# Projections placed behind the down product, and five score banks in the steps without maxima

## What was changed

In blocks n >= 3 of the first stage the q, k and v projections of block n - 2, with their splits and copies, move from behind the third hidden chunk to right behind the down product of block n - 1, ahead of the second hidden chunk; the transposes that they need move ahead of the down product, and the early maxima and the statistics move by a place. In the tail's steps z = 1 to 7 the scores may use five banks, the two of `ps_a[1]` with the three; from z = 1 on, both rounds of probability products stand behind all four scores. The warm-up at the start has 18 products instead of 22.

```diff
-WARM_UP = 22
+WARM_UP = 18
...
-def plan_score(u, s, k):
-    i = GH * (STEPS * u + s) + k
-    return i % 3, i - 2
...
+def plan_scores():
+    plan, used = {}, [0] * 5
+    for u in range(2 * GROUPS):
+        for s in range(STEPS):
+            z = tail_step(u >= LAST - 1, u % 2, s)
+            for k in range(GH):
+                banks = range(5) if z is not None and 1 <= z < XT_STEP + LEAD - 1 else range(3)
+                bank = min(banks, key=lambda b: used[b])
+                plan[u, s, k] = bank, used[bank]
+                used[bank] = GH * (STEPS * u + s) + k + 1
+    return plan, used[3:]
...
-        score_banks = [ps_b[0], ps_b[1], ps_m]
+        score_banks = [ps_b[0][:, :], ps_b[1][:, :], ps_m[:, :], ps_a[1][:, 0, :], ps_a[1][:, 1, :]]
+        scores, lent_free = plan_scores()
...
     # ScalarE, first stage
                 silu_chunk(n, 0, pairs[gate_pair(n, 0)][0])
                 if n >= 2:
                     copy_xT(2, n - 2)
+                if n >= 3:
+                    split_upper(n - 2)
+                    if n < NBLK - 1:
+                        copy_xT(1, n + 1)
+                    copy_v(n - 2)
                 silu_chunk(n, 1, pairs[gate_pair(n, 1)][0])
...
     # VectorE, first stage
+                if n >= 3:
+                    split_lower(n - 2)
+                    early_max(n, 1)
                 if n >= 1:
                     second_stats(n - 1)
                 gated(n, n % 2, 1, pairs[gate_pair(n, 1)][1])
-                early_max(n, 1)
+                early_max(n, 2)
                 gated(n, n % 2, 2, pairs[gate_pair(n, 2)][1])
-                early_max(n, 2)
+                early_max(n, 3)
...
     # TensorE, transposes of the last stage
+                if stage == 3 and n < 2:
+                    pe.wait_ge(exp_done, lent_free[n])
...
     # TensorE, first stage
                 hidden(n, n, 0, pairs[gate_pair(n, 0)])
                 if n != FIRST_EARLY:
                     early_max(n, 0)
+                if n >= 3:
+                    transpose_xn(2, n - 2)
+                    pe.wait_ge(v_copied, n - 2)
                 if n >= 1:
-                    if n >= 3:
-                        pe.wait_ge(v_copied, n - 2)
                     down(n - 1, n - 1)
                 if n == FIRST_EARLY:
                     early_max(n, 0)
-                if n >= 2:
-                    transpose_xn(2, n - 2)
+                if n == 2:
+                    transpose_xn(2, 0)
                 if n >= 3:
+                    pe.wait_ge(xT_copied, T_INDEX[2, n - 2] + 1)
                     pe.wait_ge(lower_done, 2 * (n - 2))
+                    project_qk(n - 2)
+                    if n < NBLK - 1:
+                        transpose_xn(1, n + 1)
+                    early_max(n, 1)
+                    pe.wait_ge(res_done, n)
+                    project_v(n - 2)
+                    pe.wait_ge(lower_done, 2 * (n - 1))
                 elif n > 0:
                     pe.wait_ge(silu_done, CH * n)
                     pe.wait_ge(hid_done, CH * n)
                 hidden(n, n, 1, pairs[gate_pair(n, 1)])
-                early_max(n, 1)
-                if n < NBLK - 1:
+                early_max(n, 2)
+                if n < 3:
                     transpose_xn(1, n + 1)
                 pe.wait_ge(silu_done, CH * n + 1)
                 pe.wait_ge(hid_done, CH * n + 1)
                 hidden(n, n, 2, pairs[gate_pair(n, 2)])
-                early_max(n, 2)
-                if n >= 2:
+                early_max(n, 3)
+                if n == 2:
...
     # TensorE, scores
-                bank, free = plan_score(u, s, k)
+                bank, free = scores[u, s, k]
                 if free > 0:
                     pe.wait_ge(exp_done, free)
+                elif bank >= 3:
+                    pe.wait_ge(max_done, 2 * STEPS * 2 * GROUPS)
...
     # TensorE, a step of attention
                             scores_b(u, c, half, s, k)
-                            if k == 1:
+                            if k == 1 and (z is None or z == 0):
                                 pv_behind(u, g, c, s, 0)
-                        pv_behind(u, g, c, s, 1)
+                        if z is None or z == 0:
+                            pv_behind(u, g, c, s, 1)
+                        else:
+                            pv_whole(u, s)
                         if z in PROJ_STEPS:
                             project(PROJ_STEPS.index(z))
```

More of the change, by code:

```diff
@@ L101, in step_order @@
     return LONE_ORDER if u == LAST or u == LAST - 1 and s >= STEPS - LEAD else ORDER
-def plan_score(u, s, k):
-    i = GH * (STEPS * u + s) + k
-    return i % 3, i - 2
-def past(count):
-    return not isinstance(count, int) or count > 0
 def tail_step(last, half, s):
@@ L118, in tail_step, with past @@
     return z if last and z >= 0 else None
+def plan_scores():
[9 more added lines that the diff above has]
+    return plan, used[3:]
+def past(count):
+    return not isinstance(count, int) or count > 0
 def macaron(nc, x_in, wqkv_t, qk_b, v_b, wo_t, out_b, wg_t, wu_t, wd_t, out):
@@ L562, in _ @@
                     act.wait_ge(attn_w_loaded, 16 * 5)
-                if n >= 2:
-                    split_upper(n - 2)
-                    copy_v(n - 2)
+                    split_upper(0)
+                    copy_v(0)
             for n in (NBLK - 2, NBLK - 1):
@@ L588, in unit @@
                             act.wait_ge(pv_done, g - 1)
-                        act.activation(probs[:, s % 2, h, :], score_banks[plan_score(u, s, k)[0]][:, :], ACT.Exp,
+                        act.activation(probs[:, s % 2, h, :], score_banks[scores[u, s, k][0]], ACT.Exp,
                                        scale=SCALE_QK).then_inc(exp_done, 1)
@@ L729, in _ @@
                     dve.wait_ge(attn_w_loaded, 16 * 5)
-                if n >= 2:
-                    split_lower(n - 2)
-                early_max(n, 3)
+                if n == 2:
+                    split_lower(0)
             lead_max(len(EARLY_MAX))
@@ L929, in first_ffn @@
                 hidden(n, n, 2, pairs[gate_pair(n, 2)])
-                early_max(n, 2)
-                if n >= 2:
-                    pe.wait_ge(xT_copied, T_INDEX[2, n - 2] + 1)
+                early_max(n, 3)
+                if n == 2:
+                    pe.wait_ge(xT_copied, T_INDEX[2, 0] + 1)
                     pe.wait_ge(silu_done, CH * n + 2)
                     pe.wait_ge(hid_done, CH * n + 2)
-                    if n == 2:
-                        pe.wait_ge(attn_w_loaded, 16 * 5)
-                    project_qk(n - 2)
+                    pe.wait_ge(attn_w_loaded, 16 * 5)
+                    project_qk(0)
                     pe.wait_ge(res_done, n)
-                    project_v(n - 2)
-                early_max(n, 3)
+                    project_v(0)
             pe.wait_ge(consts_set, 1)
@@ L971, in scores_b @@
                 rows = head_rows(j, ALL_ROWS)
-                pe.matmul(score_banks[bank][:, :], k_stack[rows, c, a, s * P:(s + 1) * P],
+                pe.matmul(score_banks[bank], k_stack[rows, c, a, s * P:(s + 1) * P],
                           q_stack[rows, c, half, a, :],
@@ L992, in pv, with pv_whole @@
                     mm.then_inc(pv_done, 1)
+            def pv_whole(u, s):
+                before = STEPS * u + s - 1
+                for part in range(2):
+                    pv(before // STEPS, before // STEPS // 2, None, before % STEPS, part)
             def pv_behind(u, g, c, s, part):
@@ L1002, in pv_behind @@
                 elif part == 0:
-                    for both in range(2):
-                        pv(u - 1, (u - 1) // 2, c, STEPS - 1, both)
+                    pv_whole(u, s)
             def last_qk(n):
```

## What the kernel has to compute

```python
def _L0_ffn_ref(x, w_gate, w_up, w_down):      # weights dequantized by 1/127
    h = jax.nn.silu(jnp.einsum('bsd,hd->bsh', x, wg)) * jnp.einsum('bsd,hd->bsh', x, wu)
    return jnp.einsum('bsh,dh->bsd', h, wd)    # hidden size 384

def _L0_attn_ref(x, qkv_w, qkv_b, out_w, out_b):
    ...
    scores = jnp.einsum('bnhd,bmhd->bhnm', q, k) / jnp.sqrt(jnp.float32(HEAD_DIM))
    attn = jax.nn.softmax(scores, axis=-1)
    out = jnp.einsum('bhnm,bmhd->bnhd', attn, v).reshape(b, n, EMBED)
    return jnp.einsum('bne,fe->bnf', out, out_w) + out_b

x = x + 0.5 * _L0_ffn_ref(_layernorm(x, axis=-1), ...)
x = x + _L0_attn_ref(_layernorm(x, axis=-1), ...)
x = x + 0.5 * _L0_ffn_ref(_layernorm(x, axis=-1), ...)
```

## Baseline

| what | value |
|---|---|
| time, median of 3 runs | 832.07 us (832.05 to 832.25) |
| the profiled execution, its own time | 833.28 us |
| its span | 831.5 us |
| TensorE busy | 820.8 us (99%) |
| VectorE busy | 728.1 us (88%) |
| ScalarE busy | 625.1 us (75%) |
| granted TensorE clock | 1.00 in every slice |
| exponential of 128x512 (L589) | 596 ns each |
| score product of 33 or 35 rows by 512 columns, start to end | 442 to 446 ns each |
| gated product of 128x512 on VectorE (L651) | 690 ns each |
| TensorE, VectorE, ScalarE busy in 150 to 700 us | 548.08, 542.43, 490.08 us of 550 |
| the same in 740 to 760 us | 20.00, 9.86, 15.00 us of 20 |
| the same in 75 to 90 us | 15.00, 11.30, 5.05 us of 15 |

### Its profile

One profiled execution on the slowest core, in us unless ns is written; L12 is line 12 of the kernel. 1 busy time (PEld: TensorE's weight loads), 2 busy tenths in 40 slices (PEclk: granted clock), 3 DMA queues, 4 the chain that ended last, 5 costly groups with the idle time before them and its releaser, 6 DMA issues.

```text
span 831.5 us, 17361 instructions
## 1 busy us (share of the span) xinstructions
PE 820.8 (99%) x7032; PEld 351.1 (42%) x7032; DVE 728.1 (88%) x888; ACT 625.1 (75%) x1140; POOL 108.3 (13%) x202
## 2 busy tenths in 40 slices
PE   8999999999999999999999999999999999999998
PEld 6665553333333333333333333333333333344666
DVE  4676789999999999999999999999999999944453
ACT  2342338889888888888888888988888888876222
POOL 4854421000000020000000200000002000002200
PEclk9999999999999999999999999999999999999999
DMA  5125242111112121202021302111112200001111
GB/s 153 54 68 192 74 163 81 42 42 40 39 30 52 40 58 45 53 16 54 15 56 43 83 18 51 32 37 43 38 48 78 53 16 3 16 3 43 54 39 39
DMA packets 26731, 43.74 MB, mean 53 GB/s; under 512 B 9356, under 2 KB 15500, under 8 KB 24604
## 3 DMA queue, kind: packets, MB, share of 16 engines
q1 hardware_dynamic: 26652, 42.64, 18.4%
HBM read 24.77 MB, written 17.56 MB: 51 GB/s over the span
## 4 chain that ended last, share of the span: by engine, by line
PE 86%; DVE 5%; SPq 2%; DMA 2%; ACT 2%; POOL 1%; issue 1%; DVEq 0%; POOLq 0%
PE ps_a L958 35%; PE ps_o L988 32%; DVE nmax L675 4%; PE ps_o L856 4%; PE ps_a L843 3%; PE ps_a L847 2%; PE ps_b L972 2%; PE ps_b L843 1%; PE ps_b L847 1%; DMA q_stack<-xn 1%; PE ps_b L876 1%; PE ps_m L972 1%; PE ps_m L839 1%; ACT o_sb L576 1%; DMA k_stack<-k_halves_scratch 1%
## 5 line engine op out<-in xcount | busy, mean ns | idle before, releaser
L675 DVE TENSOR_REDUCE nmax<-ps_a 128x1 f32<-128x1024 f32 x512 | 618.0, 1221 | 11.3 <-PE ps_a L958 9.3
L589 ACT ACTIVATE work<-ps_b 128x512 f32<-128x512 f32 x683 | 388.0, 596 | 50.8 <-PE ps_b L972 8.9
L958 PE MATMUL ps_a<-k_stack,q_stack 33*128 33x512 f32 x1024 | 367.8, 442 | 2.6 <-DMA k_stack<-k_halves_scratch 1.7
L988 PE MATMUL ps_o<-work,v_all 128*18 128x256 f32 x4096 | 318.0, 385 | 0.0
L972 PE MATMUL ps_b<-q_stack,k_stack 35*128 35x512 f32 x683 | 275.8, 446 | 0.8
L958 PEld LDWEIGHTS ps_a<-k_stack,q_stack 33*128 33x128 f32 x1024 | 151.3, 184 | 214.6 <-DVE nmax L675 193.2
L589 ACT ACTIVATE work<-ps_m 128x512 f32<-128x512 f32 x341 | 203.1, 596 | 23.7 <-PE ps_b L972 2.3
L972 PE MATMUL ps_m<-q_stack,k_stack 35*128 35x512 f32 x341 | 152.2, 446 | 0.4
L988 PEld LDWEIGHTS ps_o<-work,v_all 128*18 128x18 f32 x4096 | 70.4, 96 | 180.7 <-issue 89.1
L972 PEld LDWEIGHTS ps_b<-q_stack,k_stack 35*128 35x128 f32 x683 | 113.3, 184 | 9.7 <-ACT work L589 6.1
L501 POOL CAST m_halves<-nmax 128x16 fp32r<-128x16 f32 x32 | 6.3, 198 | 544.8 <-DVE nmax L675 544.8
(11 more groups left out here) (71 smaller groups left out, 368.3 us busy)
## 6 DMA issues: line engine op xcount, KB each, us to landing
q_stack<-q_halves_scratch SPq DMA_DIRECT2D x64, 128.0 KB
k_stack<-k_halves_scratch SPq DMA_DIRECT2D x64, 128.0 KB
k_halves_scratch<-parts SPq DMA_DIRECT2D x9, 512.0 KB, 4.0
outputs_scratch<-o_sb SPq DMA_DIRECT2D x16, 256.0 KB, 2.0
q_halves_scratch<-parts SPq DMA_DIRECT2D x14, 256.0 KB, 2.5
xn<-outputs_scratch SPq DMA_DIRECT2D x8, 256.0 KB, 3.6
xT<-inverse_sums_scratch SPq DMA_DIRECT2D x8, 256.0 KB, 3.3
out<-x SPq DMA_DIRECT2D x7, 256.0 KB, 2.3
```

The source lines that it names most:

```text
L589: act.activation(probs[:, s % 2, h, :], score_banks[plan_score(u, s, k)[0]][:, :], ACT.Exp, scale=SCALE_QK).then_inc(exp_done, 1)
L675: dve.tensor_reduce(nmax[:, half, j, a, t:t + 1], (bank or ps_a[j])[:, :, :], AX.XY, ALU.max, negate=True).then_inc(max_done, 1)
L958: mm = pe.matmul((bank or ps_a[j])[:, kh, :], q_stack[rows, c, half, a, q0:q0 + P], k_stack[rows, c, a, kh * 512:(kh + 1) * 512], start=Tr ...
L988: mm = pe.matmul(ps_o[VW * h:VW * h + 2 * HR, cols], v_all[:, g // BG * KT + s, at:at + 2 * HR], probs[:, s % 2, h, cols], start=(u % 2 == ...
```

## On the chip

New time over old: 1.0025, so close to no change.

| what | before | after |
|---|---|---|
| time, median of 11 runs each | 832.33 us (831.94 to 835.27) | 835.00 us (834.76 to 835.31) |
| ratio of the means to before, 95% interval | | 1.0025 (1.0016 to 1.0035) |
| profiled execution, its own time and span | 833.28 and 831.5 us | 835.0 and 833.2 us |

The kernel became slower by 2.7 us in the medians. The two traces differ by 1.7 us, since the profiled execution of before is 0.95 us above its median.

The account below looks back on a forecast made before the run. VectorE's maxima were to pace the untouched middle steps, ScalarE's exponentials the tail. With the front about even (0.8 + 1.75 - 2.7) and the tail saving 3.1 us, 832.1 - 3.1 = 829.0 us, range 826.3 to 831.3.

Parts of the forecast that it names:

- The first stage ends about even: Block iterations ahead of attention: 0.8 us and 1.75 us saved, 2.7 us lost to waits, so about even.
- The waits in the pair: Last hidden chunk and next block's first share a bank pair; TensorE waits 0.9 us in blocks 3 and 4, 2.7 us altogether.
- Four warm-up products fewer save 0.8 us: At the start: TensorE free 1.4 us earlier, but rows are normalized only at 8.36 us, so about 0.8 us saved.
- The 1.75 us wait for the first attention load goes: First stage: block 1's projection comes about 3.9 us earlier, so this 1.75 us load wait disappears.
- A projection leaves 0.7 us of idle time on ScalarE instead of 1.15 us: Tail with five banks: next score follows two products and the projection, 2.66 us against 1.96 us of exponentials.
- Five projections save 3.5 us, less 0.4 us where three banks return: Tail: 0.7 us saved at each of five projections behind the first step, less some 0.4 us in the last steps: 3.1 us.
- The strongest way to the other side: Front blocks: VectorE's later statistics stall each by 1.5 us, 7.5 us in all, giving 834 us; slower had chance 0.08.

## Looking back

### Why the prediction was wrong

The forecast was 829.0 us, 3.1 us faster; the change made the kernel 2.7 us slower (832.33 to 835.00 us). Between the traces, where the change cost 1.7 us, the miss is 4.8 us: 3.0 us of it in the first stage, forecast as even, and 1.8 us in the tail, which gained 1.3 us and not 3.1 us. The main cause is in the first stage: with the q, k and v projections moved from behind the third hidden chunk to behind the down product, the third chunk and the next block's first one follow each other in one pair of PSUM banks, and TensorE stands until SiLU and the gated product have emptied it. This wait, with a smaller one behind the moved projections, cost 1.6 us in each of blocks 3 and 4, the two without maxima (12.93 and 13.00 us instead of 11.32 and 11.31 us). With nothing changed but which pair each chunk uses, so that these neighbours differ, 4.5 us came back: 836.52 us with the new first stage alone became 832.04 us.

Point by point:

- **The first stage ends about even (0.8 us from the warm-up, 1.75 us from a load wait, less 2.7 us of waits for bank pairs).** This is the step that failed; it ended 3.0 us late in the trace of the changed kernel, and alone it took 836.52 us, 3.9 us above before. In the forecast's own terms the traces give 0.05 + 1.75 - 4.8 us.
  - *The waits in the pair, 0.9 us in each of blocks 3 and 4 and 0.3 us in each of three later ones.* The mechanism was right and the size was off. The profile notes 0.94 us of idle time there, close to the forecast, but what counts is when products start: the next block's first one started 1.11 us late (1.97 us behind its neighbour instead of 0.86 us), and the second chunk, waiting for the split of the moved projections, 0.40 us late (1.29 us instead of 0.89 us); products behind a wait took about 0.1 us more again. That is 1.6 us a block and not 0.9 us, and the forecast had no term for the second chunk's wait. With other pairs 1.6 us came back in block 3 and 1.2 us in block 4. The three later blocks lost about 0.4, 0.3 and 0.7 us against the same order with other pairs (15.07, 15.02 and 15.24 us against 14.65, 14.69 and 14.57 us).
  - *Four warm-up products fewer save 0.8 us.* Next to nothing was saved. The four were priced at the mean of all, 0.36 us each and 1.4 us together, but the trace of before has 6 or 7 of the small matmuls in each us from 2 to 7 us, and 10 and 12 in the next two (two matmuls make a warm-up product), and the whole warm-up became only 0.76 us shorter (7.88 to 7.12 us). The first transpose started 0.77 us earlier (8.53 instead of 9.30 us), so the 0.8 us was met there by luck. And ScalarE's first SiLU also waits for a memset of `v_all` on GpSimd, which ends at 14.1 us before and 14.2 us after; that wait grew from 1.0 to 1.83 us, the wait of TensorE's next hidden product behind it from 0.82 to 1.65 us, and block 3 began 0.05 us earlier. That is inside the spread between executions: block 3 began at 37.69, 37.94 and 38.11 us in the three traces with 22 products and at 37.64, 37.99 and 37.61 us in the three with 18. The prediction followed the path as far as the normalized rows and not to its next join.
  - *The 1.75 us wait for the first attention load goes.* It went, but it was no fixed 1.75 us: two other kernels with the old first stage waited 0.91 and 2.00 us there.
- **A projection leaves 0.7 us of idle time on ScalarE instead of 1.15 us, and two steps with one take 4.7 us.** Right behind four of the five projections: the idle time was 0.68 to 0.70 us behind those of the tail steps z = 1, 3, 5 and 7, and two steps took 4.72 us, since TensorE runs the products and the projection ahead of the next score. Behind that of z = 8 it was 1.63 us instead of 1.19 us.
- **Five projections save 3.5 us, less 0.4 us where three banks return.** The four stretches from one projection to the next up to z = 7, with five banks, saved 0.51 + 0.71 + 0.70 + 0.69 = 2.6 us, of which the first had no part in the forecast's five. The steps from z = 8 on, for which the forecast took only 0.4 us off and counted savings as well, lost 1.3 us, 0.43 to 0.44 us each: with three banks the fourth score needs the step's first exponential, and both rounds of probability products now stand behind it. Putting back the old order in these steps alone took 830.34 us, against 831.48 us with the new order to the end, and the stretch became 1.29 us shorter in the traces.
- **The strongest way to the other side: VectorE, late with its statistics, stalls every first-stage block by 1.5 us.** The size was near for blocks 3 and 4, the mechanism was not: VectorE was idle for 1.02 us ahead of the gated product that TensorE waited for, and with other pairs the waits were gone with VectorE's order kept. That this way's 834 us lies near the measured 835.0 us is luck.

The first stage with other pairs and the tail with its old order from z = 8 on were not run together; 832.04 us less the 2.2 us that this tail gained alone gives an estimate of 829.8 us.

The Trainium skill, page "Perfetto Trace Analysis", section "Matmuls", says that independent groups of matmuls should rotate through different PSUM banks so that one is emptied while the next runs. This case agrees: 836.52 us with neighbours in one pair, 832.04 us with them apart. The Trainium skill, page "Perfetto Trace Analysis", section "Optimization Strategy", says that a gap that repeats alike on the engine that should be full can mean too little buffer for the next tile. The gap of 0.94 us ahead of blocks 4 and 5 repeated alike, but it went without one bank more, once each chunk used another pair.

### What to carry to other kernels

When work is moved out from between two users of one buffer, price the new neighbours first: list the buffer of each item in the new order, and where two in a row have the same one, the loss is the whole way from the last write through the readers to the next start (here 1.11 us a time), each time round. Rotate the buffers along with the order, and compare starts rather than ends: of the 1.11 us, the profile's idle time, taken from modelled ends, showed 0.94 us. An order that more banks allow should end where those banks end (here it cost 1.3 us to keep it three steps longer). And what is taken off the end of a row of equal products is priced at the rate there, not at the mean of the row.

### What the runs showed that was not expected

The wait for the first attention load differs between executions of the same first stage (1.75, 0.91 and 2.00 us in three traces). The kernels with the old first stage also scattered more (831.69 to 836.90 us in 31 runs of before, 830.47 to 835.45 us with the new tail alone) than those with the new one, where the load lands in time (836.21 to 836.76 and 831.52 to 832.24 us). The scatter goes with the granted TensorE clock. Of the 31 runs of before, the 25 with a mean of 1.000 took 831.69 to 833.24 us, and the six with 0.996 or 0.998 took 834.76 us or more; the two tails measured with the old first stage had five such runs of 20, and the kernels with the new first stage none in 31. None of the runs with a lower clock was traced, so where it fell, and whether a long wait for the load comes ahead of it, is not shown. The three traces differ by 1.1 us in that wait, and the scatter is 5 us.

The warm-up differs between executions too: with 22 products it took 7.88, 7.36 and 6.56 us, with 18 products 7.12, 6.92 and 6.29 us. In the shortest of each the first transpose waited about 0.6 us for its normalized rows, so that there a shorter warm-up could give nothing.
